# Another order of gathers and bias additions in GpSimd's first turn

### Which function is being tuned?

```python
base = jnp.einsum('bsd,od->bso', x, W_base) + b_base        # L0 ffn
...
return base + update * SCALING
...
w = weights[subjects]                                        # the mix of either layer
return jnp.einsum('bct,bcd->bdt', x, w)
...
x = x + _L0_ffn_ref(_L0_cond_ref(x, itok_B_0_15, L0_cond_weights), ...)
x = x + _L1_ffn_ref(_L1_cond_ref(x, itok_B_0_30, L1_cond_weights), L1_ffn_kernel, L1_ffn_scale)
```

### What does the change do?

GpSimd's part of the first turn is put in another order. The gather of tile 3 follows that of tile 2 at once, without a wait for the expansion of tile 1's matrices. The bias of tile 2 is added behind the gather of tile 4, and that of tile 3 directly ahead of the gather of tile 7. The waits ahead of `prepare(2, ...)` and `prepare(3, ...)` that aren't needed for their own data are taken out as well. No instruction of another engine is changed.

```diff
             gather(row_of[:, 2, :], 2)
-            pool.wait_ge(expanded, 4 * PER_TILE)
             gather(row_of[:, 3, :], 3)
-
+            prepare(0, 0, 0, recycled=False, bias_too=False)
             add_bias(2, 0)
-            prepare(0, 0, 0, recycled=False, bias_too=False)
-            add_bias(3, 0)
             prepare(1, 1, 0, recycled=False, bias_too=False)
-            pool.wait_ge(expanded, 8 * PER_TILE)
             prepare(2, 2, 0, recycled=False, bias_too=False)
-            pool.wait_ge(xt_low_ready, 6)
-            prepare(3, 3, 0, recycled=False, bias_too=False)
+            prepare(3, 3, 0, recycled=False)
```

### What did one profiled run look like?

How to read it: one execution, slowest core, us unless ns; L and a number is a source line. 1 busy time by engine, 2 the same in 40 slices (tenths; PEclk the granted TensorE clock), 3 DMA queues, 4 the chain that set the end, 5 groups by cost and what they waited for, 6 DMA issues and landing times.

```text
span 214.2 us, 4975 instructions
## 1 busy us (share of the span) xinstructions
PE 208.1 (97%) x1641; PEld 198.2 (93%) x1641; DVE 123.7 (58%) x219; ACT 125.5 (59%) x398; POOL 111.5 (52%) x134
## 2 busy tenths in 40 slices
PE   8899999699999999999999999999999999999994
PEld 3899999699999999999999999999999999999994
DVE  5677594356655555566555456665555466655553
ACT  3567666256676555566755555676555556765630
POOL 5375786744556664554566555455665555621300
PEclk9999999999999999999999999999999999999999
DMA  6991134334344444333444433344544233441112
GB/s 205 374 331 23 57 111 157 118 106 140 108 154 153 150 152 131 101 125 106 153 153 150 149 122 110 117 117 153 153 150 150 87 130 121 127 147 50 52 49 98
DMA packets 18043, 28.60 MB, mean 134 GB/s; under 512 B 2890, under 2 KB 5194, under 8 KB 18034
## 3 DMA queue, kind: packets, MB, share of 16 engines
q1 hardware_dynamic: 15410, 26.64, 36.5%
q0 software_dynamic: 2048, 1.05, 2.5%
q10 hardware_dynamic: 576, 0.79, 1.1%
HBM read 20.09 MB, written 8.39 MB: 133 GB/s over the span
## 4 chain that ended last, share of the span: by engine, by line
PE 85%; issue 5%; DVE 3%; DMA 3%; another core or an unknown queue 1%; ACT 1%; SPq 1%; DVEq 0%
PE z_ps L591 37%; PE a_ps L648 13%; PE f_ps L662 12%; PE f_ps L657 12%; PE f_ps L633 6%; PE f_ps L637 3%; DMA w_sb<-in_L_ffn_W_base 3%; DVE x L484 1%; DVE z_low L471 1%; PE a_ps L550 1%; DVE x L489 0%; PE a_ps L577 0%; PE a_ps L573 0%; PE a_ps L662 0%
## 5 line engine op out<-in xcount | busy, mean ns | idle before, releaser
L246 POOL DMA_INDIRECT gathered<-in_L_cond_weights,row_now x56 | 54.4, 972 | 13.2 <-issue 9.1
L478 DVE TENSOR_TENSOR y_low<-a_ps,y_high 128x512 fp32r<-128x512 f32 x32 | 22.1, 692 | 63.5 <-ACT y_high L348 59.8
L348 ACT ACTIVATE y_high<-a_ps 128x512 fp32r<-128x512 f32 x32 | 19.2, 600 | 67.1 <-issue 40.0
L591 PE MATMUL z_ps<-a_high,xt_high 128*128 128x256 f32 (+1 forms) x230 | 50.2, 290 | 0.0
L591 PE MATMUL z_ps<-a_low,xt_high 128*128 128x256 f32 x256 | 49.9, 277 | 0.0
L253 POOL TENSOR_TENSOR x<-x_in,bias 128x512 f32<-128x512 f32 x32 | 40.9, 1280 | 17.0 <-DVE xt_low L437 9.8
L591 PE MATMUL z_ps<-a_high,xt_low 128*128 128x256 f32 (+1 forms) x225 | 47.2, 303 | 0.0
L591 PEld LDWEIGHTS z_ps<-a_low,xt_high 128*128 128x128 f32 x256 | 40.5, 188 | 2.3
L591 PEld LDWEIGHTS z_ps<-a_high,xt_high 128*128 128x128 f32 x230 | 38.3, 188 | 2.5
L648 PE MATMUL a_ps<-blocks,x 128*128 128x128 f32 x256 | 34.0, 276 | 2.0 <-DVE x L484 2.0
L329 ACT ACTIVATE blocks<-mix_parts 32x64 fp32r<-32x64 f32 x128 | 32.5, 254 | 3.4 <-DVE mix_parts L442 0.3
(11 more groups left out here) (65 smaller groups left out, 180.1 us busy)
## 6 DMA issues: line engine op xcount, KB each, us to landing
xt_in<-in_x_t SPq DMA_DIRECT2D x32, 256.0 KB
x_in<-in_x SPq DMA_DIRECT2D x32, 256.0 KB
out_x<-x SPq DMA_DIRECT2D x31, 256.0 KB
gathered<-in_L_cond_weights,row_now POOLq DMA_INDIRECT x56
w_sb<-in_L_ffn_W_base ACTq DMA_DIRECT2D x2, 256.0 KB
w_sb<-in_L_ffn_W_base SPq DMA_DIRECT2D x2, 256.0 KB
basis_sb<-in_fourier_basis ACTq DMA_DIRECT2D x2, 129.0 KB, 3.2
bias<-in_L_ffn_b_base SPq DMA_DIRECT2D x1, 256.0 KB, 6.9
```

The source lines that it names most:

```text
L246: nc.gpsimd.indirect_dma_start(gathered[:, slot, layer, :], None, mix_rows[layer], IndirectOffsetOnAxis(rows[:, layer:layer + 1].bitcast(u ...
L478: nc.vector.tensor_tensor(out=y_low[:, slot % PAIR, :], in0=y_ps[slot % PAIR][:, :], in1=y_high[:, slot % PAIR, :].bitcast(f32), op=ALU.su ...
L591: last = nc.tensor.matmul(z_ps[slot % PAIR][:, columns], xt[:, slot % PAIR, k * P:(k + 1) * P], a[:, k, columns], start=(start and half == ...
```

### What were the times without the change?

| | us |
|---|---|
| median of 3 runs | 214.53 (214.17 to 214.65) |
| the profiled execution, its own time | 216.0 |
| its span in the trace | 214.2 |
| TensorE busy | 208.1 (97%) |
| ScalarE busy | 125.5 (59%) |
| VectorE busy | 123.7 (58%) |
| GpSimd busy | 111.5 (52%) |

### What did the forecast say?

TensorE, 97% busy, was taken to bound everything later, so savings reach the end: 214.5 - 0.5 = 214.0 us, drawn a little lower by the second wait to 213.9 us, range 212.0 to 214.8.

### Did it help?

The kernel needs nearly the same time, 0.37% less.

| | before | after |
|---|---|---|
| median of 10 runs, us | 214.34 (213.83 to 214.83) | 213.64 (212.98 to 213.98) |
| ratio to before, 95% interval | | 0.9963 (0.9947 to 0.9980) |
| the profiled execution, its own time, us | 216.0 | 213.77 |
| its span, us | 214.2 | 211.9 |
| TensorE busy, us | 208.1 (97%) | 207.8 (98%) |

The change is 0.7 us faster in the medians. The two spans differ by 2.3 us, so the two traces on their own would show too much; the profiled execution of before lies 1.7 us above its median, that of after 0.1 us above. Both profiled executions ran at a granted clock of 0.999 to 1.000.

What follows compares the result with a forecast made beforehand.

Steps and rivals of the forecast that it cites:

- the first wait: TensorE idle 0.35 us at 32.29 in the first turn, waiting for VectorE's L484; claimed to go, worth about 0.5 us with lost overlap.
- the lost overlap: Overlap of neighbouring matmuls lost around TensorE's 0.35 us idle at 32.29; regained, the two together about 0.5 us.
- the second wait: TensorE idle 1.69 us at 40.43, from VectorE's L489 held 2.43 us; chance 0.3 that it goes, worth 1.7 to 1.9 us.
- The new times of GpSimd: GpSimd's bias additions in the new order: tile 2 at about 24.8 to 26.1 us, tile 3 at about 31.9 to 33.2.
- the outcome on the slower side: GpSimd 2 us late, tile 3's bias landing on next step's L442 and L437: 1.3 us delay, 215.3 us; slower 0.12.

### Why was the prediction right, and where it was off?

**The cause is the hold, and it was read rightly.** In the old order GpSimd added the bias of tile 3 beside a small subtraction of VectorE that reads both operands from SBUF (128x32, 0.18 us alone), and VectorE stood still until the addition was done. The prediction took this from one pair of rows, a subtraction of 1.93 us that ended with an addition of 1.30 us. Four runs bear it out: it took 1.92 us again in a second trace of the old kernel; moving this one addition and nothing else gave the whole gain, 213.51 us against 214.34, ratio 0.9963 with an interval of 0.9948 to 0.9979; putting the addition back beside the subtraction in the new order brought back a hold of 1.81 us and 214.56 us; and a second addition behind the first stretched it to 3.16 us and the kernel to 215.53 us. (The traces of the last two also have a gather that landed late, some 0.26 us, which is not of the hold.) Each time the subtraction ended 0.05 to 0.06 us behind the addition.

**That both engines want SBUF at once** fits the rows in the form that the subtraction has two operands there; no run moved an operand of it to PSUM, so this is read from other operations and not tested. An operation with one operand in PSUM ran beside the moved addition at its usual 0.69 us. In the old kernel no other addition met such a subtraction, and operations of 128x512 with an operand in PSUM kept 0.68 to 0.75 us beside them. The Trainium skill's page "SBUF — State Buffer", section "Who interferes with whom", says that a VectorE instruction with two SBUF inputs contends with a GpSimd instruction that reads SBUF, and that one with at most one SBUF input outside its two-port modes does not. The traces agree on both counts, with 1.92 and 0.69 us. The same page of the Trainium skill, section "SBUF: two separate sides", has whichever of the two starts first keep the shared access for the whole instruction. The records of the second trace of the old kernel put the subtraction 0.57 us ahead of the addition that held it, so by their starts the order would be the other way round; as starts of GpSimd's records are rough, the runs leave open which engine really came first. Where an addition of the loop began 0.84 us ahead of such a subtraction, in the run that moved only the bias of tile 3, it held it until its own end as well, for 0.3 us.

**The size was too small: 0.5 us forecast for the first wait, 0.73 us found in the traces.** The medians alone would not settle it: they give 0.70 us, and the interval of the ratio spans 0.4 to 1.1 us. The prediction counted the idle time of TensorE, 0.35 us, and the lost overlap of the matmuls around it, and these two came to 0.50 us as forecast. But the stretch with the wait, from the second mixing product of tile 1 to that of tile 2, shrank by 0.60 us, from 6.88 to 6.28, and the next by 0.13 us, from 6.29 to 6.16. What the sum left out is the rest: the first eight matmuls behind the wait took 1.16 us in place of 1.05, which is 0.11 us of the next stretch. In the stretch of the hold itself, ahead of the wait, groups of eight matmuls took 1.11 us in place of 1.07, 0.10 us in all, for a reason that the runs do not give. The forecast total of 213.9 us was 0.26 us above the 213.64 measured; 0.19 of that is the median of before, which fell from 214.53 to 214.34 with more runs, so the gain is the better number to compare. The 0.1 us that the prediction added for the second wait stood for something that could not be won, and made up by luck for part of what the first was short.

**Only what comes directly behind the subtraction was 1.7 us earlier.** The prediction had everything behind it earlier by that much. The two subtractions that follow were; the addition that frees TensorE's next product began 1.0 us earlier against TensorE's work (5.17 us behind the start of tile 1's second mixing product in place of 6.16), as the operation ahead of it then waited 0.49 us for its own product. It still ended 0.42 us ahead of need, so the wait was gone.

**The second wait was no property of the kernel.** The prediction gave 0.3 to the chance that the 2.43 us hold of VectorE's last operation of tile 2, with 1.69 us of TensorE's idle time behind it, would go with the last gather moved. In a second trace of the old kernel that wait was 0.49 us, with the gather at its old place, and the execution took 214.31 us in place of the 216.0 us of the first. So it was one event of that execution, worth 1.7 us there and nothing in the medians. The prediction could have seen it: the profiled execution stood 1.5 us above the median of 214.53, about the price of that one wait. What held VectorE is not known.

**The new times of GpSimd were forecast 1.0 to 1.2 us too early.** The two additions began at 26.04 and 32.91 us where 24.8 and 31.9 were forecast. By the prediction's own terms, four gather instructions of 1.3 us and a copy of 0.45 us behind a gather that ends at 19.62, the first comes to 25.3: the copy was left out of the sum. For the rest, TensorE's own work began 0.43 us later in this execution, and gathers that began while VectorE was busy with a conversion or a subtraction from SBUF took longer than their 0.94 to 0.99 us: 1.55 us from 20.36 on, beside the conversion of the signs from 19.70 to 21.10, and 1.14 us from 23.63 on. So the sharing works in the other direction too: in all six traces every gather of more than 1.05 us began beside this conversion or an operation of VectorE with both operands in SBUF. It cost nothing here, but the addition of tile 3 ended only 0.24 us ahead of VectorE's next small subtraction, and the outcome on the slower side that the prediction named, this addition landing there, was that close to beginning.

**The rest of the change gave nothing** that was measured: the early gather of tile 3, the later bias of tile 2 and the removed waits together add no more than the noise to the move of one addition (213.64 against 213.51 us).

### What carries over to other kernels?

When a short VectorE operation shows ten times its usual length, look for a GpSimd operation that ends at the same instant, and move that, not VectorE's work: here an engine with slack held up another through a shared access, and by it the critical one, without any semaphore between the first two, so that the hold stood in the length of a row (1.93 us for 0.18) and not as a wait of VectorE. Place GpSimd's elementwise work where VectorE reads PSUM or rests, and leave a margin, since GpSimd's own schedule drifts when it is held in turn (here by some 0.8 us, in gathers of 1.55 and 1.14 us for 0.94 to 0.99). Before pricing a wait seen once, hold the profiled execution's time against the median: what only that execution has is not there to be won.

### What was not expected of the hardware?

- Two additions of GpSimd back to back (starts 1.24 us apart) let nothing of VectorE through between them: the hold was 3.16 us for an operation of 0.18 us.
- The hold is shown from 0.45 to 0.58 us ahead of the start of the addition's row, although the gather whose row stands there holds nothing by itself: with the bias of tile 3 moved away the same subtraction took 0.18 us at 28.09, beside the same gather at 27.70 to 28.64 us. Why it begins so early stays open.
- Matmuls ahead of a stall, in the same stretch, ran slightly slower (eight in 1.11 us against 1.07 us) at the same granted clock of 1.00. It is not simply the hold: with two additions, and the longest hold, they took 1.07 us. The runs do not say why.
